# Second experts' outputs added onto the stored rows by accumulating scatters, with the batch sums stored early

**Trace summary.** How to read it: one execution, slowest core, us unless ns; L and a number is a source line. 1 busy time by engine, 2 the same in 40 slices (tenths; PEclk the granted TensorE clock), 3 DMA queues, 4 the chain that set the end, 5 groups by cost and what they waited for, 6 DMA issues and landing times.

```text
span 1371.5 us, 28942 instructions
## 1 busy us (share of the span) xinstructions
PE 1209.3 (88%) x10216; PEld 700.1 (51%) x10216; DVE 991.5 (72%) x2378; ACT 912.8 (67%) x1233; POOL 692.6 (50%) x1093
## 2 busy tenths in 40 slices
PE   2675999999999999999999999999986999899990
PEld 1342445445454545454454545454432476799990
DVE  2163888888888988888888989888868462344545
ACT  1141777778687868777786877787773667577760
POOL 6324455554536464554545464655543345466760
PEclk9898999999999999999999999999996799999995
DMA  7323505050524416060515335060615210111118
GB/s 224 63 57 64 111 19 115 20 103 27 96 53 71 91 32 120 11 115 20 103 34 88 72 52 105 19 120 14 111 37 171 74 29 25 31 48 50 50 48 250
DMA packets 80300, 100.90 MB, mean 74 GB/s; under 512 B 8800, under 2 KB 56672, under 8 KB 79776
## 3 DMA queue, kind: packets, MB, share of 16 engines
q1 hardware_dynamic: 75680, 89.85, 29.9%
q0 software_dynamic: 4480, 9.22, 2.3%
HBM read 73.50 MB, written 25.01 MB: 72 GB/s over the span
## 4 chain that ended last, share of the span: by engine, by line
PE 63%; DVE 20%; issue 5%; ACT 4%; POOL 4%; DMA 3%; ACTq 0%; SPq 0%; DVEq 0%; POOLq 0%
PE PS L628 9%; PE PS L595 8%; PE PS L440 7%; PE PS L484 7%; PE PS L561 5%; PE PS L639 4%; PE PS L580 4%; PE PS L423 4%; DVE xn L824 3%; PE PS L434 2%; DVE nm L985 2%; DMA early<-gate_rows 2%; PE PS L462 2%; PE PS L570 2%; DVE ra L933 1%
## 5 line engine op out<-in xcount | busy, mean ns | idle before, releaser
L735 ACT ACTIVATE flow<-PS 128x1024 f32<-128x1024 f32 x320 | 321.2, 1028 | 129.4 <-PE PS L580 112.1
L1146 POOL TENSOR_SCALAR_AFFINE_SELECT flow<-flow 128x256 f32<-128x256 f32 (+1 forms) x448 | 191.0, 444 | 374.3 <-ACT flow L735 371.7
L595 PE MATMUL PS<-flow 128*32 128x512 f32 (+3 forms) x2048 | 181.2, 455 | 6.2 <-POOL flow L1146 6.2
L985 DVE TENSOR_REDUCE nm<-PS 128x2 f32<-128x1024 f32 x128 | 154.6, 1220 | 42.3 <-PE PS L549 38.9
L1133 POOL TENSOR_TENSOR early<-early 128x512 f32<-128x512 f32 x128 | 160.7, 1270 | 20.9 <-DMA early<-gate_rows 20.0
L484 PE MATMUL PS<-early,down 128*128 128x512 f32 x288 | 151.8, 637 | 18.4 <-POOL early L1133 17.9
L726 ACT COPY qp<-PS 2x1024 f16<-2x1024 f16 x128 | 128.5, 1004 | 51.0 <-PE PS L570 49.8
L440 PE MATMUL PS<-xnT,up 128*128 128x512 f32 x288 | 152.6, 625 | 3.7 <-DVE at L908 3.4
L987 DVE TENSOR_REDUCE nm<-PS 128x2 f32<-128x768 f32 x128 | 121.6, 950 | 32.4 <-PE PS L549 32.3
L628 PE MATMUL PS<-xsT,w1s 128*128 128x128 f32 x1152 | 141.5, 276 | 3.0 <-DVE act L1079 2.9
L1076 DVE SCALAR_TENSOR_TENSOR tanh<-tanh,PS 128x512 f32<-128x512 f32 x72 | 49.5, 687 | 130.0 <-ACT tanh L769 130.0
(11 more groups left out here) (178 smaller groups left out, 2263.3 us busy)
## 6 DMA issues: line engine op xcount, KB each, us to landing
early<-gate_rows SPq DMA_DIRECT2D x32, 1024.0 KB, 10.8
qp<-relay_q SPq DMA_DIRECT2D x64, 128.0 KB
kp<-relay_k SPq DMA_DIRECT2D x64, 128.0 KB
xsb<-xs SPq DMA_DIRECT2D x76, 64.5 KB, 1.8
relay_k<-qkh SPq DMA_DIRECT2D x32, 128.0 KB, 2.3
early<-in_w SPq DMA_DIRECT2D x1, 4096.0 KB, 14.8
out_y<-X SPq DMA_DIRECT2D x4, 1024.0 KB, 7.9
relay_q<-qkh SPq DMA_DIRECT2D x16, 128.0 KB, 2.3
```

Source lines behind the costliest of these rows:

```text
L595: ins = pe.matmul(m.PS[32 * j:32 * j + 32, m.PV, kt * P:], m.vst[b % 2][:, kt, 4 * g + j, :], m.pt[:, r, k * L + o:k * L + o + L - kt * P] ...
L735: act.activation(m.pt[:, n % RING, :], m.PS[:, i:i + 2, :].rearrange("p k c -> p (k c)"), ACT.Exp, scale=1.0 / SCALE).then_inc(s["exp"], 1)
L985: dve.tensor_reduce(nm[:, 3, 2 * n:2 * n + 2], ps, AX_X, ALU.max, negate=True).then_inc(s["max"], 1)
L1146: ins = pool.affine_select(part, part, [[0, part.shape[1]], [1, P]], ALU.is_ge, nothing, base=0, channel_multiplier=-1)
```

**Old kernel.**

| what | before |
|---|---|
| time, median of 3 | 1369.88 us |
| span of the profiled execution | 1371.5 us |
| TensorE matmuls busy | 1209.3 us (88%) |
| VectorE busy | 991.5 us (72%) |
| ScalarE busy | 912.8 us (67%) |
| GpSimd busy | 692.6 us (50%) |

**Task.**

```python
x = L0_attn_x                                    # (16, 512, 128) float32
xn = _layernorm(x, axis=-1)
x = x + _L0_attn_ref(xn, ...) + _L0_ffn_ref(xn, ...)
xn = _layernorm(x, axis=-1)
x = x + _L1_attn_ref(xn, ...) + _L1_ffn_ref(xn, ...)
return x

def _L1_ffn_ref(hidden_states, router_w, router_b, w1, w2):
    x = hidden_states.reshape(-1, d)
    route = jax.nn.softmax(x @ router_w + router_b, axis=1)
    max_prob = jnp.max(route, axis=1, keepdims=True)
    max_ind = jnp.argmax(route, axis=1)
    out = jnp.zeros_like(x)
    for e in range(8):
        a, g = jnp.split(x @ w1[e], 2, axis=1)   # 128 -> 2 * 512
        y = jax.nn.silu(a) * g @ w2[e]           # 512 -> 128
        out = jnp.where((max_ind == e)[:, None], y, out)
    out = out * max_prob
    return out.reshape(b, s, d)
```

**Modification.** The sum of input, first layer and attention (`X`) of each batch is stored to the output by a new stage `store`, soon after that batch's stage `out`. An expert tile is scaled by the routing share as ScalarE takes it out of PSUM; the share now travels with the token as a further word of its row in `xs` (130 words instead of 129). The scaled tile goes into a part of `X` whose batch is stored already, and GpSimd's indirect DMA adds it onto the output rows (`compute_op=ALU.add`). The table `ys` and the work behind the last tile are gone. The scatters of the first 26 tiles or so stand in the list behind the last batch's `store`. Rows that belong to no token carry the number of a spare output row, written into `xs` by `pads`, in twice as many transfers; so GpSimd's three operations a tile for the row numbers become one conversion on VectorE. There are twelve `xsb` buffers in place of four.

```diff
-U = 4
-NTAB = NTILE + U
+U = 12
+NPAD = 2 * E1
+FIRSTS = B * NT - 2 * NT
+ROW = D + 2
+NTAB = NTILE
 EPS = 1e-5
...
+    spare = B * L + i[:, None] + P * np.arange(NPAD)[None, :]
+    put(K_SP, np.stack([spare, 0 * spare], 2).reshape(P, 2 * NPAD))
...
+    out=[24.55],
+    store=[24.8])
...
-LAST = [(-19.5, "w1", 0), (-4.5, "w2", 0), (-13, "spares", 0)] + [(-12.4 + 1.2 * k, "tables", k) for k in range(6)]
+LAST = [(-19.5, "w1", 0), (-4.5, "w2", 0)] + [(-12.4 + 1.2 * k, "tables", k) for k in range(6)]
...
-LAST += [(tile(n) + 0.05, "load", n + U) for n in range(NTILE)]
+LAST += [(tile(n) + 0.05, "load", n + U) for n in range(NTILE - U)]
...
+LAST += [(max(tile(n + 1) + 0.4, 25 + 0.4 * n), "scatter", n) for n in range(NTILE)]
...
-    m.xs_d = nc.dram_tensor("xs", [(E1 + 1) * CAP, D + 1], F32, kind="Internal").ap()
-    m.ys_d = nc.dram_tensor("ys", [B * L + (U + NTILE + 2) * P, D], F32, kind="Internal").ap()
+    m.xs_d = nc.dram_tensor("xs", [E1 * CAP + E1 * P, ROW], F32, kind="Internal").ap()
     m.x_d = io["x"].rearrange("b (t p) d -> p b t d", p=P)
-    m.out_d = io["out"].rearrange("b (t p) d -> p b t d", p=P)
+    m.rows_d = io["out"]
+    m.out_d = io["out"][0:B * L, :].rearrange("(b t p) d -> p b t d", b=B, p=P)
+    m.spare_d = io["out"][B * L:, :].rearrange("(j p) d -> p j d", p=P)
...
     def outputs(_, n):
         act.wait_ge(s["yo_mm"], n + 1)
-        act.wait_ge(s[f"d_ys{n % U}"], 16 * (n // U + 1))
-        act.copy(m.ysb[:, n % U, :], wk(("outputs", 0, n))[:, 0:D]).then_inc(s["ycopy"], 1)
+        if n == 0:
+            act.wait_ge(s["d_out"], 16 * (B - 2))
+        if n == FIRSTS:
+            act.wait_ge(s["d_last"], 16 * 2)
+        if n == B * NT:
+            act.wait_ge(s["d_head"], 16 * E1)
+        act.activation(m.X[:, n % (B * NT), :], wk(("outputs", 0, n))[:, 0:D], ACT.Copy,
+                       scale=m.xsb[:, n % U, D + 1:D + 2]).then_inc(s["ycopy"], 1)
...
-        then(dve.tensor_reduce(m.pmax[:, b * NT:(b + 1) * NT], m.p1[:, :, :], AX_X, ALU.max))
+        then(dve.tensor_reduce(m.xn[1][:, :, D + 1], m.p1[:, :, :], AX_X, ALU.max))
...
+    def rows(_, n):
+        u = n % U
+        dve.wait_ge(s[f"d_xs{u}"], 16 * (n // U + 1))
+        dve.tensor_copy(m.rowu[:, n:n + 1], m.xsb[:, u, D:D + 1]).then_inc(s["rows"], 1)
...
-    n = B * NT // Q
-    for q in range(Q):
-        y, xq = m.yg[:, q * n:(q + 1) * n, :], m.X[:, q * n:(q + 1) * n, :]
-        dve.wait_ge(s[f"d_xs{q}"], 16 * (NTILE // U + 2))
-        then(dve.tensor_tensor(y, y, m.pmax[:, q * n:(q + 1) * n].unsqueeze(2).to_broadcast([P, n, D]), ALU.mult))
-        dve.tensor_tensor(xq, xq, y, ALU.add).then_inc(s["final"], 1)
...
-    def rows(_, n):
-        u = n % U
-        pool.wait_ge(s[f"d_xs{u}"], 16 * (n // U + 1))
-        pool.wait_ge(s[f"d_ys{u}"], 16 * (n // U + 1))
-        if n:
-            pool.wait_ge(s["nextspare"], n)
-        pool.tensor_scalar(m.isno[:, :], m.xsb[:, u, D:D + 1], 0.0, m.spare[:, 0:1], ALU.is_lt,
-                           ALU.mult).then_inc(s["spare"], 1)
-        pool.wait_ge(s["spare"], n + 2)
-        pool.tensor_scalar(m.rowu[:, u:u + 1], m.isno[:, :], m.xsb[:, u, D:D + 1], None, ALU.add).then_inc(s["rows"], 1)
-        pool.tensor_scalar(m.spare[:, :], m.spare[:, :], float(P), None, ALU.add).then_inc(s["nextspare"], 1)
-
-    def outputs(_, n):
-        u = n % U
+    def scatter(_, n):
+        if n == 0:
+            pool.wait_ge(s["d_out"], 16 * (B - 2))
+            pool.wait_ge(s["d_last"], 16 * 2)
+            pool.wait_ge(s["d_spare"], 16)
         pool.wait_ge(s["ycopy"], n + 1)
         pool.wait_ge(s["rows"], n + 1)
         alone()
-        pool.indirect_dma_start(m.ys_d, bass.IndirectOffsetOnAxis(ap=m.rowu[:, u:u + 1], axis=0),
-                                m.ysb[:, u, :], None).then_inc(s[f"d_ys{u}"], 16)
-
-    share = dict(stats0=stats0, stats1=stats1, q=q, gated=gated, score=scores, rope=rope, sort=sort, spares=spares, rows=rows,
-                 outputs=outputs)
+        pool.indirect_dma_start(m.rows_d, bass.IndirectOffsetOnAxis(ap=m.rowu[:, n:n + 1], axis=0),
+                                m.X[:, n % (B * NT), :], None,
+                                compute_op=ALU.add).then_inc(s["d_head" if n < E1 else "d_added"], 16)
...
+        marks = const(m, K_SP).rearrange("p (j c) -> p j c", c=2)
         for e in range(E1):
             row = sp.value_load(m.ti[0:1, 0, e:e + 1], min_val=0, max_val=E1 * CAP - P)
-            sp.dma_start(m.xs_d[bass.ds(row, P), :], m.zeros[:, :]).then_inc(s["d_pad"], 16)
-        sp.dma_start(m.xs_d[E1 * CAP:E1 * CAP + P, :], m.zeros[:, :]).then_inc(s["d_pad"], 16)
+            sp.dma_start(m.xs_d[bass.ds(row, P), 0:D], m.zeros[:, 0:D]).then_inc(s["d_pad"], 16)
+            sp.dma_start(m.xs_d[bass.ds(row, P), D:], marks[:, e, :]).then_inc(s["d_pad"], 16)
+        last = m.xs_d[E1 * CAP:E1 * CAP + E1 * P, :].rearrange("(j p) c -> p j c", p=P)
+        sp.dma_start(last[:, :, 0:D], m.zeros[:, 0:D].unsqueeze(1).to_broadcast([P, E1, D])).then_inc(s["d_pad"], 16)
+        sp.dma_start(last[:, :, D:], marks[:, E1:, :]).then_inc(s["d_pad"], 16)
...
         if n == 0:
-            sp.wait_ge(s["d_pad"], 16 * (E1 + 1))
+            sp.wait_ge(s["d_pad"], 32 * (E1 + 1))
             sp.wait_ge(s["tables"], 1)
         if n >= U:
             sp.wait_ge(s["xsT_mm"], n - U + 1)
             sp.wait_ge(s["rows"], n - U + 1)
-        row = sp.value_load(m.ji[0:1, 2, n:n + 1], min_val=0, max_val=E1 * CAP)
+            sp.wait_ge(s["ycopy"], n - U + 1)
+        row = sp.value_load(m.ji[0:1, 2, n:n + 1], min_val=0, max_val=E1 * CAP + (E1 - 1) * P)
         sp.dma_start(m.xsb[:, u, :], m.xs_d[bass.ds(row, P), :]).then_inc(s[f"d_xs{u}"], 16)
 
-    share = dict(gT=gT, parts=parts, relay=relayed, w1=w1, w2=w2, pads=pads, load=load)
+    def store(b, i):
+        if b == 0:
+            sp.dma_start(m.spare_d, m.zeros[:, 0:D].unsqueeze(1).to_broadcast([P, NPAD, D])).then_inc(s["d_spare"], 16)
+        sp.wait_ge(s["x2"], b + 1)
+        sp.dma_start(m.out_d[:, b], m.X[:, b * NT:(b + 1) * NT, :]).then_inc(s["d_out" if b < B - 2 else "d_last"], 16)
...
-    n = B * NT // Q
-    for u in range(U):
-        sp.wait_ge(s[f"d_ys{u}"], 16 * (NTILE // U + 1))
-    for q in range(Q):
-        src = m.ys_d[q * n * P:(q + 1) * n * P, :].rearrange("(t p) d -> p t d", p=P)
-        sp.dma_start(m.yg[:, q * n:(q + 1) * n, :], src).then_inc(s[f"d_xs{q}"], 16)
-    for q in range(Q):
-        sp.wait_ge(s["final"], q + 1)
-        sp.dma_start(m.out_d[:, q * B // Q:(q + 1) * B // Q].rearrange("p b t d -> p (b t) d"),
-                     m.X[:, q * n:(q + 1) * n, :]).then_inc(s["d_out"], 16)
-    sp.wait_ge(s["d_out"], 16 * Q)
+    sp.wait_ge(s["d_out"], 16 * (B - 2))
+    sp.wait_ge(s["d_last"], 16 * 2)
+    sp.wait_ge(s["d_spare"], 16)
+    sp.wait_ge(s["d_head"], 16 * E1)
+    sp.wait_ge(s["d_added"], 16 * (NTILE - E1))
```

More of the change, by code:

```diff
@@ L40 @@
 SCALE = float(np.sqrt(np.float16(D)))
-K_ID, K_NEG, K_BD, K_TRI, K_ONE, K_SINB, K_COSB, K_RC, K_RS, K_SC, K_BH, K_T, K_E, K_J, K_EYE = range(15)
-WIDTHS = [P, 4 * P, P, P, P, L, L, L, L, 2 * NT, H, NT, 3 * E1 + 1, NTAB, P // 2]
+K_ID, K_NEG, K_BD, K_TRI, K_ONE, K_SINB, K_COSB, K_RC, K_RS, K_SC, K_BH, K_T, K_E, K_J, K_EYE, K_SP = range(16)
+WIDTHS = [P, 4 * P, P, P, P, L, L, L, L, 2 * NT, H, NT, 3 * E1 + 1, NTAB, P // 2, 2 * NPAD]
 KO = np.concatenate([[0], np.cumsum(WIDTHS)]).astype(int)
@@ L156 @@
     mT=[22.85],
-    out=[24.55])
-LAST = [(-19.5, "w1", 0), (-4.5, "w2", 0), (-13, "spares", 0)] + [(-12.4 + 1.2 * k, "tables", k) for k in range(6)]
+    out=[24.55],
+    store=[24.8])
+LAST = [(-19.5, "w1", 0), (-4.5, "w2", 0)] + [(-12.4 + 1.2 * k, "tables", k) for k in range(6)]
 LAST += [(-11, "pads", 0)] + [(-5, "load", n) for n in range(U)]
@@ L259 @@
     "mean0 mean1 norm0 norm1 kvr ks kv px gate at0 x1 xl logits rope low onehot base slots mparts sub0 sub1 "
[L260 to L265, removed]
+    "max heads x2 tables rowzero silu glu chain "
+    "fills kept ones var0 var1 rstd0 rstd1 qs gated rotated rows "
+    "d_x d_w d_restx d_gate d_gates d_relayq d_relayk d_relayed d_sorted d_w1 d_w2 d_pad d_out d_last d_spare d_added d_head"
+) + [f"d_xs{u}" for u in range(U)]
 class Memory:
@@ L282, in place @@
     m.token = sb("token", [P, NT])
-    m.pmax = sb("pmax", [P, B * NT])
-    m.zeros = sb("zeros", [P, D + 1])
+    m.zeros = sb("zeros", [P, D])
     m.qp = [sb(f"qp{i}", [P, HP, L], F16) for i in range(2)]
@@ L292, in place @@
     m.pt = flow[:, 2 * NT * H * VW:].rearrange("p (r c) -> p r c", r=RING)
-    m.yg = flow[:, :].rearrange("p (t d) -> p t d", d=D)
     m.wo1 = sb("wo1", [P, D])
@@ L338, in place @@
         m.rstd = sb("rstd", [P, 2, NT], where=side)
-        m.xn = [sb(f"xn{n}", [P, NT, D + n], where=side) for n in range(2)]
+        m.xn = [sb(f"xn{n}", [P, NT, D + 2 * n], where=side) for n in range(2)]
         m.xnT = [sb(f"xnT{n}", [P, L], where=side) for n in range(2)]
@@ L372, in place @@
```

(51 more changed lines are left out.)

**Effect.** Change in run time: -2.2%.

The changed kernel takes 1339.58 us, the median of four runs (1338.55 to 1341.44), against 1369.36 us before in the same comparison. The ratio is 0.9783, with a 95% interval of 0.9768 to 0.9799: faster by 29.8 us.

A forecast was written before the change was run, and what follows sets the result against it. The prediction took TensorE to bound the kernel until the last expert tile, with a 30.2 us stretch exposed behind it. Sum: 1369.9 - 30.2 + 2 + 1 = 1342.7 us; it said 1342 us, range 1335 to 1353 us.

The forecast's parts named there:

- two small terms of the sum: On the path: 2 us for the accumulating last scatter, 1 us for more pad transfers and twelve loads.
- The removed stretch: Behind the last scatter's landing: read-back, VectorE's multiply and add, last store; 30.2 us, all on the path, removed whole.
- The last scatter: At the end: it reads, adds and writes instead of only writing; 2.23 us becomes 3 to 5 us, booked +2.
- More pad transfers and twelve first loads instead of four: Ahead of the tiles: first expert tile and second weights delayed a few us, mostly filled by attention work; booked 1 us.
- The backlog: Scatters start near 1192 us, some 27 of 72 tiles waiting; 2.07 us each, room for several times a plain one.
- the forecast reason for it: Rival: accumulating scatters run one behind another at 3 us or more, ending at 1408 us; chance of slower 0.10.
- GpSimd's three small operations: Per expert tile: GpSimd loses three small operations; it isn't the bound, so that gives nothing.

**Why the prediction came out, and which step of it missed.**

Main cause: the work behind the last expert tile is gone. Before, 33.65 us passed between the last matmul and the end (the scatter's landing, the read-back of the token-ordered table, eight VectorE passes, the last store); after, 4.42 us. The difference is 29.2 us, and the timed gain is 29.8 us. With only the read-back and the combination taken out of the kernel before, and each batch's sum stored early, it took 1341.4 us against 1369.1 us. The time came out close to the forecast 1342 us; two small terms of the sum were too large, and that the scatters kept up was partly luck.

- **The removed stretch, forecast at 30.2 us.** Right. TensorE's work was the same in both (1209.3 and 1209.6 us busy), so all that stood behind it came off the end. Taken out alone it gave 27.8 us by the times, and in the traces it shortened the part from the last batch's sum to the end from 187.9 to 158.0 us; with the whole change that part is 158.6 us.
- **The last scatter, forecast to land in 3 to 5 us instead of 2.23 us, booked at 2 us.** The landing is within the forecast: 3.2 us from the start of the issue to the end of the span. The booked term was nearly twice what it cost. From the last matmul it was 3.34 us to the landing before and 4.42 us to the end of the span after, 1.1 us more. The Trainium skill's page "DMA: Bandwidth & Descriptors", section "Anatomy of one DMA — SWDGE (gpsimd) path", puts a fixed cost of about 2 us on such a transfer, most of it the write receipt of the target memory. The plain scatter's 2.23 us agrees with that in size; what it is spent on no run here shows.
- **More pad transfers and twelve first loads instead of four, said to delay the first expert tile by a few us and booked at 1 us.** Mis-sized: it cost nothing. The first load began at 1062.6 us after and 1067.9 us before, 5.3 us earlier, about as much as the last batch's sum came earlier (4.9 us), and the first tile's first matmul began at 1072.0 us against 1080.0 us; from the last batch's sum to the last matmul it is 154.2 us against 154.3 us.
- **The backlog: scatters start near 1192 us, 2.07 us is to be had for each, and "there is room for an accumulating scatter to cost several times a plain one".** The start was right (1191.6 us; 21 tiles waited, not the forecast 27), the last clause wrong. Room for several times the cost was read from the queue's packets, 2.3% of the engines' span; against the 1.063 us of an issue the 2.07 us are less than twice. And what sets the rate is GpSimd's issue: 1.56 us busy and 0.30 us between, 1.86 us a scatter, against 1.26 us for a plain one back to back (0.96 + 0.30). That left a tenth of the 2.07 us. The backlog was gone at 1303 us. With the first scatter held back until 1261.7 us, and nothing else changed, the kernel took 1400.5 us in one run, slower than before the change. So a kernel that gets slower was closer than it was made out; it would have come through the issue, and no run shows the forecast reason for it, rows read before they are written. That the backlog cleared was luck so far as the reason given for it goes.
- **GpSimd's three small operations, said to give nothing since GpSimd isn't the bound.** That holds for the kernel before; for the changed one it wasn't tested, and the rows speak against it. The three took 0.82 us a tile (before, from 1130 to 1335 us; busy us, mean ns of one):

```profile
L1181 POOL TENSOR_SCALAR isno<-xsb,spare 128x1 f32<-128x1 f32 x63 | 21.0, 334 | 3.4
L1184 POOL TENSOR_SCALAR rowu<-isno,xsb 128x1 uint32<-128x1 f32 x62 | 17.8, 288 | 6.5
L1185 POOL TENSOR_SCALAR spare<-spare 128x1 f32<-128x1 f32 x62 | 12.4, 200 | 0.0
```

  Beside 72 scatters at 1.86 us from 1191.6 us on, another 0.82 us for each of the 39 to 51 tiles still to come (twelve may have been loaded ahead) would put the end of the last issue near 1358 to 1367 us, where it was at 1335.6 us. This is an estimate; no run has it. By it, moving them to VectorE was needed for the gain.
- **What the prediction left out: what the twelve buffers are for.** It counted them as a small cost. With four buffers the changed kernel took 1358.6 us, 19 us more, as each load had to wait until ScalarE had scaled the tile four before it; with four buffers and the share copied out ahead, it took 1339.1 us. So without the buffers, or something in their place, the change would have given 10.6 us (1369.1 against 1358.6 us) instead of 29.8 us.

What stays open is a small rest. By the times, 1341.4 us without the read-back and 1339.6 us with the whole change, up to some 2 us more may be the rest of the change; the runs overlap. By the traces none of that lies behind the last batch's sum. Whether the rest of the change gains anything ahead of it, the spread of the runs doesn't let one tell.

**What to carry to other kernels.**

When one engine bounds a kernel to the last tile, whatever waits for all tiles stands fully exposed behind it; adding each tile onto its destination as it is finished turns that stretch into one last landing. Two costs then go with it: every scatter's issue on GpSimd, with whatever else GpSimd does for a tile, must fit into the time left for it, backlog included, which is read from the issue's own duration and not from the queue's share; and a buffer that carries a scalar for a late step is held until that step, so copy the scalar out or have more buffers. Compare both with the time that a tile takes before calling either of them free.

**What the hardware showed that was not expected.**

Plain indirect scatters of 128 rows, issued back to back every 1.26 us for some 27 us, brought TensorE, ScalarE and VectorE nearly to a halt (ScalarE idle for 17.28 us and VectorE for 21.99 us at a stretch), while the same scatters every 1.80 us, and accumulating ones every 1.86 us, left TensorE busy throughout. Between 1200 and 1230 us TensorE was busy for 8.74 us in the first case and 30.00 us in the other two. The granted clock stood at 0.50, the lower of its two levels (1.2 GHz), between 1210 and 1230 us, when TensorE was busy for 5.01 of the 20 us. The DMA engines weren't full: their mean share over those 30 us was 0.14, against 0.50 with accumulating scatters, which did no harm. What it is that the engines waited for isn't shown by any row ("remote" and "issue" are what the trace names). One more thing the trace does show: from 1196 to 1224 us the queues that bring the engines' instructions moved not a single packet, and from 1210 to 1224 us the hardware queue, which carries the loads, moved none either; with the same scatters every 1.80 us the 28 us saw 5 packets of instructions, and 1438 of the hardware queue against 282. Engines that got no instructions would stand still like this, and engines that stand still for another reason would ask for none; the rows don't tell which came first, and the cause stays open. In that kernel the slower issue of the accumulating scatter is thus a help: with the plain, faster one it took 27 us longer.
